# Row fetches shared out anew between ScalarE, SyncE and GpSimd, with 32 offsets in a load

## The chip, the core and the metric

The kernel runs on one core of a Trainium2 chip. The metric is the device time of one execution in microseconds (us); lower is better. A core has TensorE (PE), VectorE (DVE), ScalarE (ACT), GpSimd (POOL) and SyncE (SP), each with an instruction queue of its own; semaphores are all that orders one against another. ScalarE and SyncE can issue DMAs between their other instructions, and POOL issues the indirect ones.

## The reference

A graph layer over 12500 nodes and 200000 edges sorted by destination, with 128 features. In short:

```python
h = relu(layernorm(x))
w = edge_weight / segment_sum(edge_weight, dst)[dst]
feat = relu(h @ W_pool + b_pool)
neigh = segment_max(feat[src] * w[:, None], dst)
rst = h @ W1_self + neigh @ W1_neigh + b1
h2 = relu(rst / norm(rst))
neigh2 = segment_sum(h2[src] * w[:, None], dst) / deg
out = x + relu(h2 @ W2_self + neigh2 @ W2_neigh + b2)
```

What costs the time is `feat[src]` and `h2[src]`: for each of the 200000 edges a row of 512 bytes from a table in HBM, twice.

## The kernel before, in words

The edges lie on 128 partitions with 1563 steps each; step t of a phase handles one edge on every partition, 128 edges in all. Phase 1 works on the table `feat_tab` with a running maximum, phase 2 on `h_tab` with a running sum. Ahead of phase 1 the tables' first form is computed, and behind each phase stands a node stage that picks the ends of the runs out of the scan and makes the next table, or the output.

A step goes through three engines. Its 128 rows come into a tile; ScalarE multiplies them by the edge weights into PSUM (`multiply`, the activation in line 776), into one of two banks of four steps each (`scaled`, lines 440 to 442); VectorE combines them with the step before (`combine`, lines 962 to 986). Before each fourth multiply ScalarE waits until VectorE has combined the group of four that held the bank (line 775). SyncE stores the scan in blocks of 16 steps (line 539).

There are five ways by which a step's rows come:

- POOL gathers them with one indirect DMA (`edge_phase`, lines 643 to 651) into one of the NG = 16 slots of the tile `G`; from the seventeenth gather on it waits until the multiply that used the slot is done (line 649). `GORD` (line 107) lists the steps that are left to POOL: 1364 in phase 1 and 1411 in phase 2.
- ScalarE fetches them itself (`fetch_rows` and `fetch_row`, lines 732 to 751): at each step, ahead of the multiply, it issues on the mean RATE = 2.25 DMAs of one row (512 bytes) into the tile `GA`, so 128 rows take 56.9 steps. `ROWA` lists the 25 and 26 steps of the phases that get their rows so. The row's byte offset comes from a register, and the registers are filled RL = 16 at a time by a load from the tile `IX` (line 750).
- SyncE does the same (`fetch_rows`, lines 547 to 560): SB = 36 rows ahead of the store of each block of 16 steps, into the tile `GP`, with a load of 16 offsets in line 556. `ROWS_SP` lists 26 steps in each phase.
- In phase 1, 88 steps (`XAT`, every fifth from 128 to 563) have their rows of `x` loaded and projected on the spot, without a gather.
- 160 steps in 40 groups of four ("quads", `QUADS` in lines 31 to 34) are picked out of the table in SBUF by TensorE: VectorE writes a one-hot tile (`pick`, line 1061), and TensorE multiplies it into the table in six matmuls of 128x512 (`picks`, lines 1258 to 1260), 49 such picks for a quad. The quads stand from step 568 on in phase 1 and through all of phase 2.

The order on each engine is written out by hand: ScalarE goes step by step (fetches, wait, multiply), SyncE block by block (loads and stores of other tables, fetches, wait, store of the scan). `GA` and `GP` have two slots each; the first row of a fetched step waits until the step two before has been multiplied (lines 747 and 553), and a multiply waits for all 128 rows (lines 762 and 766). `row_step` (line 82) and `sync_step` (line 95) choose a fetched step far enough behind its last row.

Of the kernel before, what the change touches and what calls it, by code (L numbers as in the profile page):

```python
# [5 lines left out]
P = 128  # L6
# [5 lines left out]
TS = 1563  # L12
EP = TS * P
T = 16
NB = (TS + T - 1) // T
# [23 lines left out]
def quad_steps(u):  # L39

    phase, t, n = QUADS[u]
    t = (t + n + 25) // 4 * 4
    while t % 16 == 8 or phase == 0 and any(t + i in XAT for i in range(4)):
        t += 4
    return range(t, t + 4)
# [28 lines left out]
SCALAR_LAG = 6  # L74
PAT = {(QUADS[u][0], t): (u, i) for u in range(QN) for i, t in enumerate(quad_steps(u))}
RL = 16
NGS = 2
RATE = 2.25
STEPS = (SEQ, range(TS))


def row_step(phase, m):

    b = (STEPS[phase][int(P * (m + 1) / RATE)] + 8 + T - 1) // T
    return [t for t in range(T * b + 11, T * b + 7, -1) if phase or t not in XAT][0]


ROWA = [(phase, row_step(phase, m)) for phase in range(2) for m in range((25, 26)[phase])]
NRA = [len([1 for ph, t in ROWA if ph == phase]) for phase in range(2)]
AAT = {pt: m for m, pt in enumerate(ROWA)}  # L90
SB = 36
NGP = 2


def sync_step(phase, m):

    b = (P * (m + 1) + SB - 1) // SB + 1
    return [t for t in range(T * b + 8, T * b + 12) if (phase, t) not in AAT and (phase or t not in XAT)][0]


ROWS_SP = [(phase, sync_step(phase, m)) for phase in range(2) for m in range(26)]
NRP = 26
PAIR = {pt: m for m, pt in enumerate(ROWS_SP)}
ORDER = [{t: n for n, t in enumerate(steps)} for steps in STEPS]
assert all(t < TS and pt not in PAT for pt in ROWA + ROWS_SP for t in pt[1:])
FETCHED = set(ROWA) | set(ROWS_SP)
GORD = [(0, t) for t in SEQ if (0, t) not in PAT and (0, t) not in FETCHED] + \
# [32 lines left out]
def tiles_of(g):  # L140


    if g >= NGR:
        return range(NGR * GT + (g - NGR) * GT, NGR * GT + (g - NGR + 1) * GT)
    return range(g * GT, min(g * GT + GT, NT))


def steps_of(b):
    return range(b * T, min(b * T + T, TS))
# [31 lines left out]
def build(nc, x, src, srcq, srcr, dstx, ew, w_pool, b_pool, w1s, w1n, b1, w2s, w2n, b2, out):  # L181
# [8 lines left out]
    with ExitStack() as ctx:  # L190
        def sb(name, shape, dt=F32):
            return ctx.enter_context(nc.sbuf_tensor(name, shape, dt))
# [4 lines left out]
        def sem(name):  # L197
            return ctx.enter_context(nc.semaphore(name))
# [3 lines left out]
        G = sb("G", [P, NG, D])  # L202
        GA = sb("GA", [P, NGS, D])
        GP = sb("GP", [P, NGP, D])
        IX = sb("IX", [P, P], I32)
# [26 lines left out]
        at = [0]  # L232
# [109 lines left out]
        s_sst = [sem(f"s_sst{i}") for i in range(NS)]  # L342
        s_arow = [sem(f"s_arow{i}") for i in range(NGS)]
        s_prow = [sem(f"s_prow{i}") for i in range(NGP)]
        s_ixl = sem("s_ixl")
# [135 lines left out]
        def _(sp):  # L481
# [31 lines left out]
            def store_blocks(phase):  # L513
# [5 lines left out]
                for b in range(NB):  # L519
                    r = steps_of(b)  # L520
                    if (phase, b) in SOURCES:
                        load_sources(SOURCES[phase, b])
                    if phase == 0:
                        for g in own_groups(b - 3):
                            load_feat(g)
                        for g in own_groups(b - 1):
                            store_own1(g)
                    if phase:
                        for g in range(NGR):
                            if b == own_load_block(g):  # L530
                                load_nodes(g)
                            if b == own_store_block(g):
                                store_own(g)
                    fetch_rows(phase, b)
                    m = len(r) if b < NB - 1 else LAST
                    sp.wait_ge(s_cmb, phase * TS + r[0] + m)
                    if phase == 0:
                        sp.wait_ge(s_wc, b + 1)
                    sp.dma_start(tab[:, r[0]:r[0] + m, :], SR[phase][:, b % NS, 0:m, 0:w])\
                        .then_inc(s_sst[b % NS], 16)  # L540
# [4 lines left out]
            ahead = []  # L545

            def fetch_rows(phase, b):

                for q in range(SB * b, min(SB * (b + 1), P * NRP)):
                    k, p = phase * NRP + q // P, q % P  # L550
                    if p == 0 and k >= NGP:
                        ph, before = ROWS_SP[k - NGP]
                        sp.wait_ge(s_mul, ph * TS + before + 1)
                    if p % RL == 0:
                        ahead[:] = [sp.alloc_register(f"prow{k}_{p + r}") for r in range(RL)]
                        sp.load(ahead, IX[len(ROWA) + k:len(ROWA) + k + 1, p:p + RL])
                    at = sp.snap(ahead[p % RL], donate=True)
                    sp.dma_start(GP[p:p + 1, k % NGP, :].bitcast(U8),  # L558
                                 flat[phase][bass.ds(at, 4 * D)].rearrange("(a d) -> a d", a=1))\
                        .then_inc(s_prow[k % NGP], 16)  # L560

# [138 lines left out]
        def _(act):  # L700
# [29 lines left out]
            ahead = []  # L730

            def fetch_row(to, phase, reg, s):

                at = act.snap(reg, donate=True)
                act.dma_start(to.bitcast(U8), flat[phase][bass.ds(at, 4 * D)].rearrange("(a d) -> a d", a=1))\  # L735
                    .then_inc(s, 16)

            def fetch_rows(phase, t):

                if t not in ORDER[phase]:  # L740
                    return
                n = ORDER[phase][t]
                for q in [q for q in range(int(RATE * n), int(RATE * (n + 1))) if q < P * NRA[phase]]:
                    k, p = phase * NRA[0] + q // P, q % P
                    if p == 0 and k >= NGS:
                        ph, before = ROWA[k - NGS]
                        act.wait_ge(s_mul, ph * TS + before + 1)
                    if p % RL == 0:
                        ahead[:] = [act.alloc_register(f"arow{k}_{p + r}") for r in range(RL)]
                        act.load(ahead, IX[k:k + 1, p:p + RL])  # L750
                    fetch_row(GA[p:p + 1, k % NGS, :], phase, ahead[p % RL], s_arow[k % NGS])

            def multiply(phase, t):
                n = slot_of(phase, t)
                fetch_rows(phase, t)
                if (phase, t) in PAT:
                    u, i = PAT[phase, t]
                    act.wait_ge(s_pq, u + 1)
                    v = pT[0][:, i, :]
                elif (phase, t) in AAT:  # L760
                    k = AAT[phase, t]
                    act.wait_ge(s_arow[k % NGS], 16 * P * (k // NGS + 1))
                    v = GA[:, k % NGS, :]
                elif (phase, t) in PAIR:
                    k = PAIR[phase, t]
                    act.wait_ge(s_prow[k % NGP], 16 * P * (k // NGP + 1))
                    v = GP[:, k % NGP, :]
                elif n is None:
                    act.wait_ge(s_feat, NGR + XAT[t] // GT + 1)
                    v = XR[:, XAT[t], :]  # L770
                else:
                    arrived(act, s_g, n)
                    v = G[:, n % NG, :]
                if t % 4 == 0 and (phase or t >= 8):
                    act.wait_ge(s_cmb, phase * TS + max(t - 4, 0))
                act.activation(scaled(t), v, ACT.Copy, scale=EW[:, t:t + 1]).then_inc(s_mul, 1)  # L776
                if (phase, t) in TAKEN:
                    u = TAKEN[phase, t]
                    act.wait_ge(s_od, (u + 1) * NJ)
                    act.wait_ge(s_pq, u)  # L780
                    act.activation(ROWS[phase], picked(u), ACT.Copy).then_inc(s_ac, 1)
# [16 lines left out]
            for b in range(NB):  # L798
                r = steps_of(b)
# [28 lines left out]
            for g in range(NGR):  # L828
                r = tiles_of(g)
# [16 lines left out]
            for b in range(NB):  # L846
                for t in steps_of(b):
                    multiply(1, t)
                    split(1, t)
                    if t in OWN:  # L850
                        g = OWN[t]
                        if g < NGR:
                            n = len(tiles_of(g))
# [573 lines left out]
```

## Time and profile before

| | |
|---|---|
| time of the kernel, median of 3 runs | 3902.45 us (3900.16 to 3903.63) |
| the profiled execution | 3907.62 us |
| its span, from the first to the last instruction | 3905.9 us |
| busy: PE, DVE, ACT, POOL | 3314.4, 3001.7, 1433.6, 2906.9 us |
| row fetches of ScalarE | 3200 in phase 1, 3328 in phase 2 |
| row fetches of SyncE | 3328 in each phase |
| gathers of POOL | 1364 in phase 1, 1411 in phase 2 |

The profile is of one execution. Issuing a DMA, loading a register and waiting don't count as busy, so an engine that issues thousands of DMAs looks idler than its queue is. "Idle before, ended by issue" is idle time of an engine in which its queue was doing such things. In a row of the trace "ACTq" and "SPq" are the queues of ScalarE and SyncE themselves.

### The profile page before, as it was taken

The page shows a single profiled execution, that of the slowest core. Times are in us where ns is not written, and L with a number is a line of the kernel's source. Part 1 is how long each engine was busy: PE and PEld are TensorE (multiplying, and loading weights), DVE is VectorE, ACT ScalarE, POOL GpSimd, SP SyncE. Part 2 cuts the span into 40 slices and gives each one's busy share as a digit, 9 for nine tenths or more (in the row PEclk, how much of TensorE's full clock was granted, in tenths as well). Part 3 has the DMA queues.
Part 4 walks back from the last instruction along what each step waited for, and adds up shares of the span by engine and source line. Part 5 has one row for each costly group of instructions (what it writes and reads, how often), then busy time and mean ns, then how long its engine had stood idle before and what let it go on. Part 6 is the DMA issues. An engine that isn't in the chain of part 4 may idle for free.

```text
span 3905.9 us, 77790 instructions
## 1 busy us (share of the span) xinstructions
PE 3314.4 (85%) x15262; PEld 1709.8 (44%) x15531; DVE 3001.7 (77%) x6733; ACT 1433.6 (37%) x4020; POOL 2906.9 (74%) x3075
## 2 busy tenths in 40 slices
PE   4356664499999999997568999999999999999956
PEld 3254442244444444443323444444444444444424
DVE  6578886588888888887557788888888888888855
ACT  5345553333333333333453333333333333333321
POOL 7777776677777777777767777777777777777776
PEclk8566665699999999999778999999999999999977
DMA  6455333344444433333533444444444444444356
GB/s 204 129 167 145 118 119 106 114 126 121 118 123 123 116 113 126 113 117 119 144 112 115 129 122 126 128 126 128 126 131 123 126 129 124 130 120 134 113 157 192
DMA packets 295498, 503.29 MB, mean 129 GB/s; under 512 B 70564, under 2 KB 212644, under 8 KB 270180
## 3 DMA queue, kind: packets, MB, share of 16 engines
q1 hardware_dynamic: 184068, 294.22, 22.5%
q0 software_dynamic: 97888, 200.72, 20.0%
q10 hardware_dynamic: 13056, 3.37, 0.7%
q14 instruction: 364, 2.98, 0.2%
q8 instruction: 122, 2.00, 0.2%
HBM read 260.17 MB, written 237.86 MB: 128 GB/s over the span
## 4 chain that ended last, share of the span: by engine, by line
PE 26%; ACTq 21%; DMA 10%; issue 9%; POOL 8%; DVE 4%; DVEq 4%; ACT 4%; SPq 3%; POOLq 0%
ACTq L735 15%; DMA G<-h_tab,SRC 9%; ACTq L750 5%; POOL G L640 4%; PE pM L1259 4%; PE pM L1258 4%; PE pM L1260 4%; DVEq L977 3%; PE pR L1259 3%; POOL U L640 3%; PE pR L1260 3%; PE pR L1258 3%; PE pH L1232 2%; SPq L558 2%; DVE S L983 2%
## 5 line engine op out<-in xcount | busy, mean ns | idle before, releaser
L640 POOL DMA_INDIRECT G<-h_tab,SRC x1411 | 1334.4, 946 | 444.7 <-issue 291.2
L640 POOL DMA_INDIRECT G<-feat_tab,SRC x1364 | 1296.4, 950 | 447.0 <-issue 278.7
L776 ACT ACTIVATE pM<-G,EW 128x128 f32<-128x128 f32 x1440 | 532.8, 371 | 1087.4 <-issue 808.7
L1061 DVE TENSOR_SCALAR CP<-pH,kcode 128x1024 bf16<-128x1024 bf16 x1225 | 911.7, 744 | 2.9 <-PE pM L1260 0.4
L776 ACT ACTIVATE pT<-G,EW 128x128 f32<-128x128 f32 x1335 | 491.8, 370 | 882.4 <-issue 636.7
L1061 DVE TENSOR_SCALAR U<-pR,kcode 128x1024 bf16<-128x1024 bf16 x735 | 547.7, 745 | 19.9 <-PE pM L1260 8.1
L1232 PE MATMUL pH<-CP 128*128 128x98 bf16 x1563 | 299.0, 359 | 222.9 <-DVE CP L999 222.9
L1258 PE MATMUL pC<-CP,A 128*128 128x512 bf16 x1246 | 473.8, 380 | 9.6 <-DVE CP L1061 7.7
L1259 PE MATMUL pC<-CP,A 128*128 128x512 bf16 x1248 | 474.8, 380 | 4.7 <-DVE CP L1061 3.2
L1258 PE MATMUL pM<-CP,A 128*128 128x512 bf16 x1150 | 436.5, 380 | 8.5 <-DVE CP L1061 7.1
L1259 PE MATMUL pM<-CP,A 128*128 128x512 bf16 x1152 | 437.4, 380 | 1.4
L980 DVE SCALAR_TENSOR_TENSOR S<-S,C,pT 128x128 f32<-128x128 f32 x782 | 272.0, 348 | 210.4 <-ACT pT L776 128.0
L983 DVE SCALAR_TENSOR_TENSOR S<-S,M,pM 128x128 f32<-128x128 f32 x780 | 270.6, 347 | 180.0 <-ACT pM L776 108.8
L1260 PE MATMUL pC<-CP,U 128*128 128x512 bf16 x1069 | 406.2, 380 | 1.2
L983 DVE SCALAR_TENSOR_TENSOR S<-S,M,pT 128x128 f32<-128x128 f32 x782 | 271.2, 347 | 145.2 <-ACT pT L776 80.1
L980 DVE SCALAR_TENSOR_TENSOR S<-S,C,pM 128x128 f32<-128x128 f32 x780 | 271.4, 348 | 135.8 <-ACT pM L776 71.4
L1260 PE MATMUL pM<-CP,U 128*128 128x512 bf16 x986 | 374.4, 380 | 1.1
L1232 PEld LDWEIGHTS pH<-CP 128*128 128x128 bf16 x1563 | 221.3, 146 | 314.4 <-DVE CP L999 261.0
L1259 PE MATMUL pM<-U,A 128*128 128x512 bf16 x770 | 295.9, 384 | 17.6 <-DVE U L1061 16.5
L1258 PE MATMUL pM<-U,A 128*128 128x512 bf16 x765 | 294.1, 384 | 2.4 <-DVE U L1061 1.2
L1260 PE MATMUL pM<-U 128*128 128x512 bf16 x764 | 293.0, 383 | 0.7
L1259 PE MATMUL pR<-U,A 128*128 128x512 bf16 x671 | 259.1, 386 | 1.1 <-issue 0.2
(203 smaller groups left out, 4097.0 us busy)
## 6 DMA issues: line engine op xcount, KB each, us to landing
scan<-S SPq DMA_DIRECT2D x97, 1032.0 KB
scan<-S SPq DMA_DIRECT2D x97, 1024.0 KB
GP<-feat_tab SPq DMA_DIRECT2D x3328, 0.5 KB
GA<-h_tab ACTq DMA_DIRECT2D x3328, 0.5 KB
GP<-h_tab SPq DMA_DIRECT2D x3328, 0.5 KB
GA<-feat_tab ACTq DMA_DIRECT2D x3200, 0.5 KB
G<-h_tab,SRC POOLq DMA_INDIRECT x1411
G<-feat_tab,SRC POOLq DMA_INDIRECT x1364
```

The costliest lines, as they stand in the source:

```text
L640: pool.indirect_dma_start(out=dst, out_offset=None, in_=table, in_offset=bass.IndirectOffsetOnAxis(ap=idx, axis=0)).then_inc(s, 16)
L735: act.dma_start(to.bitcast(U8), flat[phase][bass.ds(at, 4 * D)].rearrange("(a d) -> a d", a=1))\
L750: act.load(ahead, IX[k:k + 1, p:p + RL])
L776: act.activation(scaled(t), v, ACT.Copy, scale=EW[:, t:t + 1]).then_inc(s_mul, 1)
L977: dve.drain()
L980: ins = dve.scalar_tensor_tensor(out=o, in0=prev, scalar=C[:, t:t + 1], in1=g, op0=ALU.add, op1=ALU.max)
L983: ins = dve.scalar_tensor_tensor(out=o, in0=prev, scalar=M[:, t:t + 1], in1=g, op0=ALU.mult, op1=ALU.add)
L1061: dve.tensor_scalar(HOT[phase][:, k % NHOT, :], sources(phase).bitcast(BF16), kcode[:, j:j + 1], None, ALU.is_equal).then_inc(s_o2, 1)
L1232: ins = pe.matmul(pH[:, 0:NT], LO[:, v, :, i % 8], HI[:, v, :, i % 8], start=(t == 0), stop=(t == TS - 1))
L1258: pe.matmul(picked(u), AB[:, v, 0, :], hot, start=(v == 0), stop=False)
L1259: pe.matmul(picked(u), AB[:, v, 1, :], hot, start=False, stop=False)
L1260: ins = pe.matmul(picked(u), low_tile(phase, v), hot, start=False, stop=(v == NT - 1))
```

## The change

ScalarE's rate is 2.75 rows for a step from step 600 of phase 1 on and in all of phase 2, and stays 2.25 before. SyncE's rate is 28 rows for a block in blocks 7 to 36 of phase 1 and 40 in all others. Both load 32 offsets at a time instead of 16. How many steps each engine fetches follows from the rates: 28 and 32 on ScalarE, 27 and 30 on SyncE; POOL's list becomes shorter by as many, 1360 and 1401 gathers.

```diff
 RL = 16
+RLA = 32
 NGS = 2
-RATE = 2.25
 STEPS = (SEQ, range(TS))
+RATE = [[2.25 if phase == 0 and t < 600 else 2.75 for t in STEPS[phase]] for phase in range(2)]
+OWED = [[int(sum(rate[:n])) for n in range(len(rate) + 1)] for rate in RATE]
+NRA = [len([n for n, t in enumerate(STEPS[phase]) if t < TS - 3 * T and OWED[phase][n] // P < OWED[phase][n + 1] // P])
+       for phase in range(2)]
...
 def row_step(phase, m):
 
-    b = (STEPS[phase][int(P * (m + 1) / RATE)] + 8 + T - 1) // T
+    n = min(n for n, owed in enumerate(OWED[phase]) if owed >= P * (m + 1))
+    b = (STEPS[phase][n] + 8 + T - 1) // T
...
-ROWA = [(phase, row_step(phase, m)) for phase in range(2) for m in range((25, 26)[phase])]
-NRA = [len([1 for ph, t in ROWA if ph == phase]) for phase in range(2)]
+ROWA = [(phase, row_step(phase, m)) for phase in range(2) for m in range(NRA[phase])]
 AAT = {pt: m for m, pt in enumerate(ROWA)}
-SB = 36
 NGP = 2
+RLP = 32
+PACE = [[28 if phase == 0 and 7 <= b < 37 else 40 for b in range(NB)] for phase in range(2)]
+DUE = [[sum(pace[:b]) for b in range(NB + 1)] for pace in PACE]
...
-    b = (P * (m + 1) + SB - 1) // SB + 1
+    b = min(b for b in range(NB + 1) if DUE[phase][b] >= P * (m + 1)) + 1
...
-ROWS_SP = [(phase, sync_step(phase, m)) for phase in range(2) for m in range(26)]
-NRP = 26
+NRP = [len([b for b in range(NB - 2) if DUE[phase][b] // P < DUE[phase][b + 1] // P]) for phase in range(2)]
+ROWS_SP = [(phase, sync_step(phase, m)) for phase in range(2) for m in range(NRP[phase])]
...
-                for q in range(SB * b, min(SB * (b + 1), P * NRP)):
-                    k, p = phase * NRP + q // P, q % P
+                for q in range(DUE[phase][b], min(DUE[phase][b + 1], P * NRP[phase])):
+                    k, p = phase * NRP[0] + q // P, q % P
...
-                    if p % RL == 0:
-                        ahead[:] = [sp.alloc_register(f"prow{k}_{p + r}") for r in range(RL)]
-                        sp.load(ahead, IX[len(ROWA) + k:len(ROWA) + k + 1, p:p + RL])
-                    at = sp.snap(ahead[p % RL], donate=True)
+                    if p % RLP == 0:
+                        ahead[:] = [sp.alloc_register(f"prow{k}_{p + r}") for r in range(RLP)]
+                        sp.load(ahead, IX[len(ROWA) + k:len(ROWA) + k + 1, p:p + RLP])
+                    at = sp.snap(ahead[p % RLP], donate=True)
...
-                for q in [q for q in range(int(RATE * n), int(RATE * (n + 1))) if q < P * NRA[phase]]:
+                for q in range(OWED[phase][n], min(OWED[phase][n + 1], P * NRA[phase])):
...
-                    if p % RL == 0:
-                        ahead[:] = [act.alloc_register(f"arow{k}_{p + r}") for r in range(RL)]
-                        act.load(ahead, IX[k:k + 1, p:p + RL])
-                    fetch_row(GA[p:p + 1, k % NGS, :], phase, ahead[p % RL], s_arow[k % NGS])
+                    if p % RLA == 0:
+                        ahead[:] = [act.alloc_register(f"arow{k}_{p + r}") for r in range(RLA)]
+                        act.load(ahead, IX[k:k + 1, p:p + RLA])
+                    fetch_row(GA[p:p + 1, k % NGS, :], phase, ahead[p % RLA], s_arow[k % NGS])
```

## Rows read from the trace of the kernel before

**Rows 1.** Line 640, POOL's gathers: count, ns min/median/max, first and last start in us.
```profile
L640 POOL DMA_INDIRECT G<-h_tab,SRC x1411: 941/947/962, 2002.3 to 3766.3; - x177
L640 POOL DMA_INDIRECT G<-feat_tab,SRC x1364: 941/947/3932, 115.0 to 1857.2; - x195
```

**Rows 2.** Timeline of POOL behind phase 2: start, duration, [idle before <-releaser].
```profile
3773.17 0.95 POOL L640 DMA_INDIRECT U<-scan,eidx  x1 [5.33 <-DMA scan<-S]
```

**Rows 3.** Waits of ACT from 470 to 725 us: us in total, times, longest.
```profile
ACT pT L776 <- DMA GP<-feat_tab: 30.4, 4, 13.7
```

**Rows 4.** Waits of POOL from 470 to 725 us.
```profile
POOL G L640 <- ACT pT L776: 38.9, 37, 14.0
```

**Rows 5.** Timeline of SyncE's queue in phase 1, one block of 16 steps.
```profile
666.14 16.25 SPq L558 DMA_DIRECT2D GP<-feat_tab  x36
...
682.95 7.24 SPq L558 DMA_DIRECT2D GP<-feat_tab  x14
```

**Rows 6.** Busy time of the multiplies (line 776) in two windows, with their count.
```profile
829.90:1777.70 947.80, 310.42 (x841) 0.98 0.40 120
...
2741.10:3681.30 940.20, 310.18 (x841) 1.00 0.44 127
```

**Rows 7.** Same windows: PE, PEld, DVE, ACT, POOL busy (x), PEclk, DMA share, GB/s.
```profile
829.90:1777.70 947.80, 942.30 (x4336) 462.35 (x4421) 797.79 (x1620) 325.38 (x906) 716.49 (x758) 0.98 0.40 120
2741.10:3681.30 940.20, 926.75 (x4320) 433.60 (x4407) 770.57 (x1564) 323.72 (x870) 710.57 (x753) 1.00 0.44 127
```

**Rows 8.** Waits of DVE from 2741.1 to 3681.3 us, for one of the two banks.
```profile
DVE S L983 <- ACT pM L776: 54.8, 48, 3.6
```

**Rows 9.** Timeline of ACT and its queue in phase 2: clean steps, and one with a load.
```profile
2702.11 0.37 ACT L776 ACTIVATE pM<-G,EW 128x128 f32<-128x128 f32 x1 [0.27 <-issue]
...
2702.75 0.37 ACT L776 ACTIVATE pM<-G,EW 128x128 f32<-128x128 f32 x1 [0.27 <-issue]
...
2703.70 0.37 ACT L776 ACTIVATE pM<-G,EW 128x128 f32<-128x128 f32 x1 [0.57 <-DMA G<-h_tab,SRC]
...
2705.67 0.34 ACT L776 ACTIVATE pT<-pT,EW 128x128 f32<-128x128 f32 x1 [0.30 <-issue]
2705.74 2.46 ACTq L735 DMA_DIRECT2D GA<-h_tab  x3
2708.26 0.34 ACT L776 ACTIVATE pT<-pT,EW 128x128 f32<-128x128 f32 x1 [2.24 <-issue]
```

**Rows 10.** Line 750, ScalarE's loads of 16 offsets.
```profile
L750 ACTq TENSOR_LOAD <-IX x408: 1182/1306/4092, 112.2 to 3671.4; - x136
```

**Rows 11.** Line 735, ScalarE's row fetches of phase 2.
```profile
L735 ACTq MOVE GA<-h_tab x3328: 29/29/29, 2003.1 to 3679.1; - x196
L735 ACTq DMA_DIRECT2D GA<-h_tab x3328: 213/214/1126, 2003.2 to 3679.2; - x196
```

**Rows 12.** Waits of ACT from 2741.1 to 3681.3 us, those not ended by issue.
```profile
ACT pT L776 <- DMA G<-h_tab,SRC: 79.3, 93, 2.2
ACT pM L776 <- DMA G<-h_tab,SRC: 55.7, 79, 1.6
ACT pM L776 <- DVE S L983: 17.1, 27, 1.6
ACT pT L776 <- DVE S L983: 15.2, 22, 1.9
```

**Rows 13.** Waits of ACT from 829.9 to 1777.7 us, those not ended by issue.
```profile
ACT pM L776 <- DVE S L980: 43.4, 44, 2.7
ACT pT L776 <- DVE S L980: 19.8, 23, 3.5
ACT U L781 <- PE pR L1260: 15.0, 7, 3.5
ACT U L781 <- PE pM L1260: 11.7, 5, 4.4
```

**Rows 14.** Window of phase 2: ACT's multiplies out of G, and POOL's gathers into it.
```profile
2002.00:3681.30 1679.30, 496.60 (x1339) 1269.20 (x1343) 0.98 0.43 125
```

## The prediction

> **What bounds the kernel now.** I read first who issues the gathers, then who waits in each stage, then one engine's cost for each step. The gathers of POOL are a metronome: in phase 2 the first of 1411 starts at 2002.3 us and the last at 3766.3 us [rows 1], which is 1.2511 us each with no hole anywhere, and the rows of the next stage start on POOL 6.9 us later [rows 2]. So phase 2 lasts as long as its gathers, and a gather less is worth 1.25 us as long as nobody else is slower. In phase 1 the 1364 gathers take 1742.2 us [rows 1] where 1363 x 1.2511 would be 1705.2: 37 us are lost. The stretch 470 to 725 us shows most of the loss: multiplies on ScalarE stood 30.4 us in four waits for GP, the tile that SyncE fetches [rows 3], and POOL then stood up to 14.0 us for a multiply to free a slot [rows 4]. The cause is on SyncE's queue: one block of 36 rows takes 16.25 us, and the next begins 16.81 us after this one did [rows 5], while POOL needs for a block there, where every fifth step has no gather, about 16 x 0.8 x 1.2511 = 16.0 us. SyncE falls back by 0.8 us a block until the multiply that wants its rows arrives first.
>
> Two stretches of 840 steps each, one late in phase 1 and one in phase 2 [rows 6], show who else is close. They take 947.8 and 940.2 us, so 1.128 and 1.119 us a step. TensorE is busy for all but 5.5 and 13.5 us of them [rows 7]; VectorE stands 54.8 us in the second for what ScalarE puts into one of the two banks alone [rows 8]. ScalarE looks idle (busy 324 us [rows 7]), but its queue is not: between its multiplies it issues row fetches.
>
> **What an edit costs on ScalarE.** Take a stretch of clean steps [rows 9]. A multiply with two rows behind it is followed by the next after 0.64 us (2702.11 to 2702.75), one with three after 0.95 us, so a row is 0.31 us; with three rows and a load of offsets it is 2.59 us, so a load costs 1.64 us in place, of which the load itself is 1.306 us at the median [rows 10]. Before: 0.64 + 0.25 x 0.31 = 0.718 us a step for 2.25 rows, and 2.25/16 = 0.1406 loads, 0.231 us: 0.948. The rest up to 1.119 is stalls of the queue (a row's issue takes 214 ns at the median and 1126 at most [rows 11], a load up to 4092 [rows 10]) and true waiting. The waiting is bounded by the rows: 167.3 us of idle ended by gathers or VectorE over 221 multiplies [rows 12], each with an ordinary gap of 0.27 or 0.57 us in it [rows 9], on the mean 0.345, so at most 91 us are waiting and ScalarE's own need is between 1.011 and 1.119 us a step. I take 1.05, nearer the low end, since clean steps alone add up to 0.948.
>
> After: half a row more a step is +0.155 us. Loads become 2.75/32 = 0.0859 a step, a saving of 0.0547 loads. If a load of 32 costs in place what one of 16 does, that is -0.090. Net +0.065: the need becomes 1.115 (1.076 to 1.184 by the bounds above).
>
> **The price of a load of 32** is in no row. It can't be less than that of 16, 1.306 us, since it does all that the shorter one did; if every register costs the same it is 2.61. In between: the sequencer writes a register with a MOVE in 29 ns [rows 11], and 16 more of those give 1.77. I take the low end, because 16 register writes at 29 ns make only 0.46 of the 1.306 us, so that most of it looks like one trip for the whole line of offsets, and because loads of one length spread little around the median apart from the few long ones.
>
> The row allows at most 1306/16 = 82 ns a register [rows 10]. The Trainium skill ("Runtime: NRT & Kernel Launch", section "Instruction fetch mechanics") speaks against the change with about 200 ns for each register of such a load, even in bulk; the trace disagrees, as 16 of them would then take 3.2 us, and by that rule 16 more would add 0.275 us a step, an estimate of some 640 us over the 2330 steps below. The Trainium skill ("DMA: Bandwidth & Descriptors", section "Latency and other measured facts") also gives a load a floor of about 600 ns; no run here shows it, and an estimate with it, 44 ns for each register, makes a load of 32 cost 2.0 us and the sum 140 us longer.
>
> **The change, part by part.** Fetched steps go from 25 + 26 to 28 + 27 in phase 1 and from 26 + 26 to 32 + 30 in phase 2, so the gathers go from 1364 to 1360 and from 1411 to 1401.
>
> Phase 1 up to step 600: SyncE's 28 rows a block cost 28/36 of 16.25 us and the store, 13.2 us, under the 16.0 of POOL, and its rows are in time; ScalarE keeps its rate and saves half its loads. The 30.4 us of waits for GP go; two gathers more fall in here (8 steps of SyncE instead of 10), +2.5. What is late next is POOL itself. **-28 us.** VectorE's waits for stores of the scan that the same late queue held up lie inside this time.
>
> Late phase 1 (steps 600 to 1515, 915 of them): a fetched step comes every 46.5 steps on ScalarE and every 51.2 on SyncE instead of 56.9 on both, 0.0059 gathers a step less, so POOL would go at 1.121 us. ScalarE needs 1.115 and hands over to VectorE through two banks of four steps, where both wait on each other: here 63.2 us over 67 multiplies end by VectorE and 26.7 us by TensorE's picks [rows 13], less 67 x 0.345, so 67 us or 0.08 a step are waiting now, and the need comes out at 1.05 again. A queue without margin doesn't lose all of that, nor nothing; I take half, 0.04: 1.155 us a step against 1.128, +24.7 us. ScalarE may fall behind before POOL feels it, as G has 16 slots; I credit 6 us. **+18 us.**
>
> Phase 2: rows are issued over 4096/2.75 = 1490 steps, and up to step 75 nothing is fetched yet and POOL alone paces. Over 1415 steps POOL would go at 1.112 us; ScalarE at 1.115 plus a hand-over of 0.025 (32.3 us over 49 multiplies [rows 12] less the ordinary gaps is 0.018 now): 1.14 against 1.119, +30. At 3681.3 us 1343 gathers had begun and 1339 had been multiplied [rows 14], so up to 12 slots, 15 us, of falling behind are free; I credit 10. **+20 us.** The last 73 steps fetch nothing, and ScalarE makes up its lag there.
>
> SyncE at 40 rows a block: the rows without loads are (16.25 - 2.25 x 1.3)/36 = 0.37 us, so 40 rows and 1.25 loads are 16.4 us and the store 0.56: 17.0 of the 17.9 to 18.1 us of a block. Nothing, as long as a load stays short; at 2.6 us a load it is 18.6 and late by 0.7 a block, but then ScalarE is later still. The wait ahead of a fetched step's first row, until its slot is free again, moves with the steps and costs nothing: by the code ScalarE multiplies a fetched step 19 to 34 steps after its last row is due, and the next one takes 46 to fill.
>
> Sum: -28 + 18 + 20 = +10 us. The profiled execution took 3907.6 us around its span of 3905.9, 5.2 over the median of the runs, so 3917.6 for it, and 3912.5 for the median; I say **3914**.
>
> **The rivals.**
> A, faster: ScalarE has the margin. If its need before was at the low bound of 1.011 to 1.02, it is 1.08 after and, with its hand-over, below POOL's 1.112. Then all gathers count, 14 x 1.25 = 17.5 us, with the 28: -45, so 3857. For it: the clean steps sum to 0.948. Against: VectorE already stands for ScalarE [rows 8]. It decides at a pace of 1.12 a step. Chance 0.27.
> Forecast, 0.36: its own range is 3885 to 3945, as half of either hand-over and of the need's uncertainty gives some 30 us.
> B, a middle price: 1.77 us a load adds 0.46 x 0.0859 = 0.040 us a step over 2330 steps, +93: 4005. For it: something must carry 16 more values. Chance 0.20.
> C, the load is paid by the register, or done in two pieces of 16, so that the change does not do what it says: +0.1125 a step, +262: 4175. For it: 82 ns a register is what the row would say if nothing else were in it. Against: a register's MOVE is 29 ns. Chance 0.17. The rule of the Trainium skill's page "Runtime: NRT & Kernel Launch" quoted above is this case with a higher price.
> D, TensorE takes over: with 5.5 us free in 840 steps of late phase 1 [rows 7], POOL's gain of 0.007 a step there is all that it leaves. It trims A by less than 5 us and is no case of its own.
>
> **How the numbers follow.** A measurement of this kernel can tell about 0.2%, 8 us, from no change. Faster: A's 0.25 and 0.05 of the forecast's, 0.30. Same: 0.12. Slower: the rest of the forecast, B and C, 0.58. The range runs from 3848, somewhat under A's value since all of the 37 us of phase 1 might go, to 4050, beyond B; C and the outer ends of A and B are left out, some 0.2.
>
> **What would show it.** Right: no wait for GP over 5 us before 800 us; the gathers of phase 1 end earlier but those of phase 2 no longer stand 1.251 us apart, with POOL waiting for multiplies; idle of multiplies ended by gathers nearly gone from phase 2; a load of 32 at about 1.3 us. Wrong: loads of 2 us or more (B, C), or gathers in phase 2 without holes (A).

## The result, and the profile after

The changed kernel takes **4103.4 us** (median of 8 runs, 4100.18 to 4109.78) against 3902.86 in the same session: ratio 1.0518, 95% interval 1.0506 to 1.0529. The forecast said 3914 with 4050 as its upper end: slower was the likelier sign, the size was out of the range.

Where it is lost, by the starts of ScalarE's multiplies in the two traces (span 3905.9 before, 4101.4 after; +195.5):

```
                                   before    after    difference   forecast
start to step 600 of phase 1        781.9    762.9       -19.0       -28
step 600 to the last of phase 1    1077.8   1147.2       +69.4       +18
between the phases                  145.6    146.4        +0.8
phase 2                            1763.5   1904.5      +141.0       +20
behind the last multiply's start    137.1    140.4        +3.3
us a step, steps 640 to 1480       1.1284   1.2212   (late phase 1)  1.155
                                   1.1193   1.2294   (phase 2)       1.14
```

The rows by line, after (line 756: ScalarE's loads of offsets; 562: SyncE's; 741 and 564: their row fetches; 646: POOL's gathers). Columns: count, ns min/median/max, first and last start in us:

```profile
L756 ACTq TENSOR_LOAD <-IX x240: 2130/2275/5771, 112.8 to 3876.4; - x120
...
L562 SPq TENSOR_LOAD <-IX x228: 2082/2182/4628, 112.6 to 3946.4; - x114
...
L741 ACTq DMA_DIRECT2D GA<-h_tab x4096: 213/214/1217, 2055.4 to 3889.6; - x196
...
L564 SPq DMA_DIRECT2D GP<-h_tab x3840: 227/228/10269, 2055.7 to 3959.1; - x192
...
L646 POOL DMA_INDIRECT G<-h_tab,SRC x1401: 938/944/962, 2053.6 to 3951.9; - x176
L646 POOL DMA_INDIRECT G<-feat_tab,SRC x1360: 938/944/3929, 114.4 to 1907.4; - x195
```

Three things stand here. A load of 32 takes 2.275 us at the median where one of 16 took 1.306 [rows 10]: the forecast had put it at the same price. One row issue of SyncE took 10.3 us, though its median is 228 ns. And the gathers of phase 2 are 10 fewer than in [rows 1] but lie 1.356 us apart (1898.3 us over 1400), not 1.251: POOL no longer sets the pace.

The waits of ScalarE in phase 2, steps 640 to 1480 (2848.8 to 3881.5 us): us in total, times, longest:

```profile
ACT pT L782 <- issue: 335.6, 377, 6.3
ACT pM L782 <- issue: 317.9, 374, 5.9
ACT pT L782 <- DMA GP<-h_tab: 22.6, 6, 8.4
ACT pT L782 <- DVE S L989: 18.6, 29, 4.8
ACT pM L782 <- DVE S L989: 15.2, 32, 0.9
ACT pM L782 <- DMA G<-h_tab,SRC: 0.6, 1, 0.6
```

The 135 us ended by gathers in [rows 12] have shrunk to 0.6, and 653.5 us end by "issue": ScalarE comes to its multiply late because its own queue was still issuing. VectorE's waits for it over the same steps, both banks (in [rows 8] one bank had 54.8):

```profile
DVE S L989 <- ACT pT L782: 113.3, 52, 9.5
DVE S L989 <- ACT pM L782: 78.2, 42, 4.4
```

The same steps as [rows 7], in windows (us; busy of PE, PEld, DVE, ACT, POOL; clock; DMA share; GB/s):

```profile
810.00:1835.80 1025.80, 948.37 (x4335) 454.61 (x4422) 795.97 (x1626) 324.53 (x906) 718.64 (x762) 0.99 0.40 110
2848.80:3881.50 1032.70, 947.36 (x4317) 429.67 (x4404) 769.51 (x1562) 324.60 (x870) 705.66 (x748) 0.99 0.41 115
```

Every engine does about the work that it did, in 1025.8 and 1032.7 us instead of 947.8 and 940.2; TensorE now has 77 and 85 us free. Nothing that counts as busy became slower, so the cause is to be looked for in what does not count: queues. The timeline of ScalarE and its queue, a stretch to set beside [rows 9]:

```profile
2866.07 0.37 ACT L782 ACTIVATE pM<-G,EW 128x128 f32<-128x128 f32 x1 [0.57 <-issue]
2866.14 0.52 ACTq L741 DMA_DIRECT2D GA<-h_tab  x2
2866.76 0.37 ACT L782 ACTIVATE pT<-G,EW 128x128 f32<-128x128 f32 x1 [0.32 <-issue]
...
2871.22 0.37 ACT L782 ACTIVATE pM<-G,EW 128x128 f32<-128x128 f32 x1 [0.57 <-issue]
2871.30 0.82 ACTq L741 DMA_DIRECT2D GA<-h_tab  x3
2872.17 0.37 ACT L782 ACTIVATE pM<-G,EW 128x128 f32<-128x128 f32 x1 [0.57 <-issue]
2872.24 3.33 ACTq L741 DMA_DIRECT2D GA<-h_tab  x3
2875.62 0.37 ACT L782 ACTIVATE pM<-G,EW 128x128 f32<-128x128 f32 x1 [3.09 <-issue]
```

A multiply with two rows behind it takes 0.69 us to the next (0.64 before), one with three 0.95 (as before). Three with a load take 3.45 us (2872.17 to 2875.62), so the load costs 2.50 in place, where it was 1.64.

### The profile page after: what moved, and what is told of

Same layout as the page of the kernel before. It is cut to its first block, busy times and chain, and to the rows that moved or that the text cites. A ratio compares the mean times of both kernels' runs of the same rounds, so it can differ in the third digit from the quotient of the medians.

```text
span 4101.4 us, 81004 instructions
## 1 busy us (share of the span) xinstructions
PE 3354.6 (82%) x15262; PEld 1702.4 (42%) x15531; DVE 2996.2 (73%) x6733; ACT 1430.0 (35%) x4020; POOL 2886.8 (70%) x3061
## 3 DMA queue, kind: packets, MB, share of 16 engines
q10 hardware_dynamic: 15360, 3.96, 1.3%
## 4 chain that ended last, share of the span: by engine, by line
ACTq 42%; issue 13%; DVE 6%; SPq 5%; DVEq 5%; ACT 5%; PE 5%; DMA 4%; POOL 3%; POOLq 0%
ACTq L741 30%; ACTq L756 11%; DVEq L983 4%; SPq L564 4%; DMA G<-feat_tab,SRC 2%; POOL U L646 2%; DVE S L989 2%; ACT pM L782 2%; ACT pT L782 2%; DVE S L986 2%; DMA GP<-h_tab 1%; POOL G L646 1%; PE pM L1206 1%; SPq L562 1%; PE pC L1265 1%
```

## The experiments

Three theories went into the first four. T: ScalarE's queue bounds, because a load costs 0.34 us and 0.061 for each register (from 1.306 and 2.275). R1: SyncE's rows come late. R2: more one-row DMAs in flight slow everything. E1 to E12 are the kernels by the numbers of their labels.

**E1, loads of 32 alone.** The kernel before, with `RL = 32` for `RL = 16`.

> The kernel before with 32 offsets a load on ScalarE and SyncE and nothing else. Theory T (ScalarE's queue is what bounds the changed kernel, and a load costs 0.34 us and 0.061 us for each register, as 1.306 us for 16 and 2.275 us for 32 give): ScalarE has margin here, so phase 2 stays at POOL's 1.251 us a gather; a block of SyncE gets 0.5 us shorter, its lag in phase 1 stays under a block, and most of the 30 us of waits for GP go: 3875 to 3885 us. Rival R1 (SyncE's lateness is the loss of the changed kernel): the same here. Rival R2 (a load of 32 holds up the queues or the DMA traffic by more than its own time, whatever the rates): slower than 3902, by 50 us or more.

3892.3 us, ratio 0.9974 (0.9964 to 0.9984). Half as many loads at 2.26 us each are a small gain, and no harm: what harms needs the higher rates. T's range ended 7 us too low.

**E2 and E3, half the registers.** The changed kernel; both engines (E2), or ScalarE alone (E3), load 16 offsets for each 32 rows and use each twice, so half of those rows are others than the reference's.

```
-    ahead[:] = [act.alloc_register(...) for r in range(RLA)]
-    act.load(ahead, IX[k:k + 1, p:p + RLA])
+    ahead[:] = [act.alloc_register(...) for r in range(RLA // 2)]
+    act.load(ahead, IX[k:k + 1, p:p + RLA // 2])
...
-fetch_row(..., ahead[p % RLA], ...)
+fetch_row(..., ahead[p % (RLA // 2)], ...)
```

> The changed kernel, but a load fills only 16 registers where the change fills 32, and each register serves two rows: the second half of a load's rows has the offsets of the first, so half of the fetched rows are the wrong ones and the output with them; the number of loads, rows and DMAs stays. T: this is the price of 1.306 us that the prediction took, so its own sum holds: 3914 us (3885 to 3945), and loads of 1.3 us. R1: about the same, as SyncE's loads are shorter too. R2 (more row DMAs slow everything, the price of a load is innocent): 4050 to 4103 us, as the traffic is the same.

> As the kernel in which a load fills half its registers, but on ScalarE alone; SyncE loads all 32. Half of the rows that ScalarE fetches are the wrong ones. T: ScalarE's queue is the bound, so nearly all comes back: 3914 to 3940 us. R1: SyncE is as late as in the changed kernel, so 4050 us or more, with waits for GP. R2: 4050 to 4103.

4065.6 us, ratio 1.0417 (1.0396 to 1.0438), and 4080.3, ratio 1.0454 (1.0433 to 1.0475). **T as the only cause fell here**: the load is back at 1.317 us and only 23 to 38 us come back. The timeline of SyncE's queue in E2 (start, duration, what, count) shows what stands behind it:

```profile
3153.46 14.76 SPq L564 DMA_DIRECT2D GP<-h_tab  x40
3168.27 0.35 SPq L545 DMA_DIRECT2D scan<-S  x1
3168.68 0.43 SPq L571 DMA_DIRECT2D U<-h_tab  x1
3169.21 22.09 SPq L564 DMA_DIRECT2D GP<-h_tab  x40
3191.35 0.36 SPq L545 DMA_DIRECT2D scan<-S  x1
3191.76 0.43 SPq L575 DMA_DIRECT2D own_tab<-F  x1
3192.29 19.67 SPq L564 DMA_DIRECT2D GP<-h_tab  x40
```

Forty rows take 14.76 us, and 22.09 or 19.67 when a second transfer (256 KB) went out ahead of them: single issues stand up to 15.1 us. In the waits of 2850 to 3700 us multiplies stand for these rows:

```profile
ACT pT L782 <- DMA GP<-h_tab: 73.5, 11, 12.4
```

**E4, the new rates with loads of 16.** `RLA = 16` and `RLP = 16` in the changed kernel.

> The changed kernel with 16 offsets a load, as before, at the new rates. T: a load of 16 costs 1.64 us in place and comes 0.172 times a step, 0.282 us, against 0.0859 x 2.61 = 0.224 us with 32: 0.058 us a step more over 2330 steps, +134: about 4237 us. If a load's price had been the same for both lengths it would be +328: 4430. R2: 4103, no change.

4210.7 us, ratio 1.0788 (1.0767 to 1.0810); the 480 loads take 1.317 us. With the rates kept, twice the loads cost 107 us more, near T's value and not R2's: the loads are on the path.

So both T and something in the row traffic had part. Theory Q: two limits of nearly the same height, ScalarE's queue and a ceiling on one-row DMAs of both engines together (about 4.3 a us, read from E2). The next four are the other corners.

**E5 and E6, SyncE's rows four to a DMA.** Every fourth offset, and the three table rows behind it with it (three of four of SyncE's rows are others than the reference's); E6 with ScalarE's half registers of E3 as well.

```
+    if p % 4:
+        continue
-    sp.dma_start(GP[p:p + 1, ...], flat[phase][bass.ds(at, 4 * D)]...(a=1))
+    sp.dma_start(GP[p:p + 4, ...], flat[phase][bass.ds(at, 16 * D)]...(a=4))
```

> The changed kernel, but SyncE brings its rows four to a DMA: every fourth offset, and the three table rows behind it with it, so three of four of its rows are others than the reference's. Its bytes and its loads stay, its DMA instructions fall to a quarter (7296 to 1824); ScalarE is as in the changed kernel. Theories: Q (two limits: ScalarE's own queue, 1.115 + 0.083 = 1.198 us a step, and beside it a ceiling on one-row DMAs of both engines together, about 4.3 a us = 1.22 us a step at 5.25 rows): the ceiling goes, ScalarE's queue stays, 4075 to 4103 us. R1 (only SyncE's lateness costs): 3870 to 3930. R2 (only the traffic of one-row DMAs costs): 3870 to 3930.

> As the kernel with SyncE's rows four to a DMA, and ScalarE loads 16 offsets for each 32 rows and uses each twice, so half of its rows are others than the reference's, too. Q: with the ceiling gone and the load back at 1.31 us, ScalarE needs about 1.15 us a step in place and the time is what the prediction's own sum gave, 3885 to 3945 us. A theory in which anything else of the change costs the 200 us (more rows through the multiply, other steps served by rows, less gathered by POOL): above 4000.

E5: 4132.0 us, ratio 1.0591 (1.0570 to 1.0612). E6: 3926.6, ratio 1.0053 (1.0038 to 1.0068). With the row traffic cut nothing is gained, some 29 us are even lost; with it cut and the load at its old price, the 200 us are gone, and the kernel stands near where the forecast's own sum had put it (its executions went from 3911 to 3931 us; the profiled one took 3912). With E3 this makes a square:

```
                                SyncE row by row    SyncE by fours
ScalarE loads 32 registers         4103 (after)        4132 (E5)
ScalarE loads 16 for 32 rows       4080 (E3)           3927 (E6)
```

Either limit alone holds the time above 4060; only lifting both frees it. The right column also takes three of four issues off SyncE's own queue; E10 and E9 tell that apart from a limit of both queues. E6's windows, to set beside those of after:

```profile
792.60:1771.70 979.10, 946.95 (x4429) 455.99 (x4428) 796.47 (x1626) 324.57 (x906) 720.35 (x764) 0.99 0.37 115
2736.80:3698.60 961.80, 939.05 (x4424) 432.11 (x4423) 772.38 (x1567) 324.52 (x869) 708.17 (x751) 1.00 0.41 124
```

979.1 and 961.8 us are 1.166 and 1.145 a step; the forecast had 1.155 and 1.14.

**E10, ScalarE's rows four to a DMA**, SyncE as changed (three of four of ScalarE's rows are others than the reference's).

> The changed kernel, but ScalarE brings its rows four to a DMA (every fourth offset and the three table rows behind it, so three of four of its rows are others than the reference's); its loads of 32 stay, SyncE is as in the changed kernel. ScalarE's DMAs fall from 2.75 to 0.69 a multiply, its queue has slack. Q: one-row DMAs fall to 2.5 a step, far under the ceiling, SyncE's issues stay short and nothing waits for its rows: 3840 to 3900 us. R1 (SyncE's own issues and loads are too many for its queue, whatever ScalarE does): its rows stay late, 4030 to 4100.

3897.1 us, ratio 0.9985 (0.9976 to 0.9995). R1 as the main cause falls: the same SyncE rows, all single, cost no 200 us when ScalarE's traffic is away. Part of R1 stands, though: in phase 2 the pace is 1.141, and the waits of 2850 to 3700 us have

```profile
ACT pT L784 <- DMA GP<-h_tab: 90.2, 11, 12.6
```

SyncE's timeline there shows why:

```profile
3200.42 16.92 SPq L564 DMA_DIRECT2D GP<-h_tab  x40
...
3217.84 16.34 SPq L564 DMA_DIRECT2D GP<-h_tab  x40
...
3234.63 0.42 SPq L571 DMA_DIRECT2D U<-h_tab  x1
3239.66 15.75 SPq L564 DMA_DIRECT2D GP<-h_tab  x40
```

Two blocks begin 17.42 us apart, the next 21.8: there one load, issued right behind the 256 KB of `U<-h_tab`, took 4.48 us. SyncE hardly waits for VectorE ahead of its store any more, 0.7 us from 2694 to 3650, where the kernel before had 32.6 from 2741 to 3681: at 40 rows a block SyncE's own queue has no slack, even alone.

**E7, E8, E9, E11: parts of the rates**, all with loads of 32 and SyncE's 28 rows in blocks 7 to 36.

```
        ScalarE late    SyncE elsewhere
E7         2.25              36
E8         2.25              40
E9         2.5               36
E11        2.75              36
after      2.75              40
```

> Only the early part of the change: ScalarE at 2.25 rows a multiply everywhere, SyncE 28 rows a block in blocks 7 to 36 of phase 1 and 36 elsewhere, both with loads of 32. Q: the waits for SyncE's rows in blocks 7 to 36 go (some 28 us by the prediction's first step, 19 in the changed kernel) on top of the 11 us that loads of 32 gave alone; one-row DMAs together stay at 4.5 a step or less: 3865 to 3885 us. If the waits in blocks 7 to 36 had another cause: 3890 to 3900.

> ScalarE at 2.25 rows a multiply everywhere; SyncE as in the changed kernel (28 a block in blocks 7 to 36, 40 elsewhere); loads of 32. 4.75 one-row DMAs a multiply. Q (ceiling of about 4.3 one-row DMAs a us): 4.75 needs 1.105 us a step, just under the 1.118 to 1.129 that the other limits set, so nothing is lost and three gathers fewer give little: 3873 to 3892 us. If SyncE's pace of 40 alone makes its rows late (R1): 3920 to 4030.

> ScalarE at 2.25, then 2.5 rows a multiply; SyncE 28, then 36 a block; loads of 32. Also 4.75 one-row DMAs a multiply, the quarter row more on the other engine. ScalarE's queue: 1.119 us a step in the kernel before in place, of which the 117 loads of 16 take 0.2006; loads of 32 at 2.67 us in place and 2.5 rows take 0.2086, and a quarter row more 0.08: about 1.13 to 1.15 with no slack left. Q: 3890 to 3930 us. If only the ceiling counts: as the kernel with SyncE at 40, 3873 to 3892.

> The changed kernel with SyncE at 36 a block where it has 40: only ScalarE's 2.75 rows and the loads are left of the late part. 5.0 one-row DMAs a multiply. Q: ScalarE's queue needs 1.20 to 1.23 a step whatever SyncE does, 4070 to 4103 us. If the ceiling alone set the changed kernel's time: 5.0 / 4.3 = 1.163 us a step, 3945 to 3970.

E7: 3884.0 us, ratio 0.9949 (0.9932 to 0.9965), **faster than both kernels**. E8: 3923.4, ratio 1.0055 (1.0038 to 1.0072). E9: 3935.7, ratio 1.0083 (1.0067 to 1.0100). E11: 4130.1, ratio 1.0587 (1.0569 to 1.0604). In E11 the ceiling is out of the way (4.04 rows a us, table below), so ScalarE's queue alone is enough for the whole loss. It is 27 us over after, and over its expectation; E5, the other kernel with SyncE relieved, is over it by 29. In both, an issue on ScalarE in phase 2 takes 251 to 252 ns on the mean, in the changed kernel 237. It is 236 to 240 in all kernels whose SyncE is behind there (E2, E3, E8, E9 and E12 too); why SyncE's backlog makes ScalarE's issues cheaper is open. E8 was a miss for Q, and inside R1's range: 40 rows on SyncE cost 39 us over E7 with ScalarE's rate untouched, where Q had seen no cost. E9 ends 6 us over its range, as late phase 1 goes at 1.171 us a step, with loads of 2.84 us on the mean there. E8's waits from 2850 to 3600 us:

```profile
ACT pT L782 <- DMA GP<-h_tab: 49.5, 7, 11.9
```

**E12, E2 with SyncE at 36**, to see whether the ceiling behaves as a rate.

> As the kernel in which both engines load 16 offsets for each 32 rows and use each twice (half of the rows are others than the reference's), with SyncE at 36 a block where that has 40: 5.0 one-row DMAs a multiply instead of 5.25, ScalarE's need about 1.145. Q with the ceiling as a rate: 5.0 / 4.3 = 1.163 us a step in late phase 1 and in phase 2, 3935 to 3970 us. If what stood behind that kernel's 1.23 us were not a rate of one-row DMAs but loads, registers or late steps: 4030 to 4070, as little is changed.

3963.5 us, ratio 1.0156 (1.0139 to 1.0173), inside Q's range: a quarter row a step less gave back 102 us of E2's, with nothing else touched, 1.170 and 1.187 us a step where 5.0/4.3 is 1.163. That fits a rate. By itself it would also fit SyncE's own queue, which has a tenth less to issue. E7 and E9 tell the two apart: SyncE's rates and loads are the same in both, and ScalarE's rate is up by a quarter row. SyncE's waits for VectorE ahead of its stores from 2750 to 3650 us, which are its slack, first in E7, then in E9:

```profile
SPq L545 <- DVE S L989: 55.9, 32, 4.0
SPq L545 <- DVE S L989: 1.5, 5, 0.4
```

Though the steps come more slowly in E9, SyncE's slack is gone, and its longest issue of a row took 12.1 us instead of 1.2. What ScalarE issues slows SyncE's issues: a limit that both queues share.

Summed up, steps 640 to 1480 of phase 2, from the records of the traces: the pace; of it the time in loads and in row issues on ScalarE's queue, and ScalarE's idle directly ahead of multiplies (about 0.075 is left where the queue never rests); one-row DMAs of both engines in a us; and the median time from a row's issue on ScalarE to its landing, 2300 to 3600 us:

```
            us/step   loads   issues   idle   one-row/us   landing us
before       1.119    0.200   0.591   0.124     4.00          2.8
after        1.229    0.232   0.652   0.096     4.27          8.5
E1           1.118    0.173   0.569   0.173     4.02          3.4
E2           1.230    0.135   0.657   0.190     4.27         11.2
E3           1.240    0.136   0.648   0.207     4.24          9.5
E4           1.276    0.247   0.712   0.065     4.11          1.5
E5           1.234    0.218   0.691   0.075     2.23          0.95
E6           1.145    0.127   0.696   0.074     2.40          0.97
E7           1.119    0.173   0.571   0.171     4.01          3.1
E8           1.157    0.203   0.533   0.218     4.09          5.3
E9           1.139    0.194   0.601   0.118     4.14          8.9
E11          1.236    0.220   0.693   0.075     4.04          1.7
E12          1.187    0.129   0.660   0.150     4.22         11.7
```

The column of idle tells who is full: E4, E5, E6 and E11 are full on ScalarE's queue with rows that land in under 2 us; E2, E3, E8, E9 and E12 have idle on ScalarE, and rows that land after 5 to 12 us. The changed kernel is close to both: idle 0.096 and 8.5 us.

The shared limit isn't one number. E11 and E4 ran at 4.04 and 4.11 rows a us and their rows landed after 1.7 and 1.5 us; at 4.09 and 4.14, in E8 and E9, it took 5.3 and 8.9. Steps come faster in the last two, and with them gathers; whether that sets the difference is not shown.

## Why the prediction was wrong, step by step

**What bounds the kernel before: held.** POOL's gathers with ScalarE's queue a few per cent behind. Its need of 1.05 a step was a little low: taking off the idle over that of a full queue (0.124 less 0.075 in phase 2), it was 1.07, and 1.09 late in phase 1.

**Half a row more, +0.155: held.** E11 against before, in phase 2: issues 0.102, the register moves 0.015 and the gaps of the queue about 0.03 more, 0.15 together.

**The price of a load of 32: the step that failed.** The text had its three values and took the low end, "the same as for 16", because 16 moves of a register at 29 ns made little of the 1.306 us. The move was the wrong neighbour: writing a register from a register says nothing of filling one from memory. Measured, 2.275 us: 0.061 for each register and 0.34 besides, nearer to paying by the register (C, 2.61) than to B (1.77). The loads were to fall from 0.231 to 0.141 us a step in place; the traces have, for the loads alone without the gaps around them, 0.200 before and 0.232 after, a rise. By the prediction's own working 0.97 us x 0.0859 x 2330 steps is +194, and its sum comes to 4108. That this is 5 us from the result doesn't show that the load was all: with it cheap, E3 still takes 4080.

The Trainium skill's floor of about 600 ns ("DMA: Bandwidth & Descriptors", section "Latency and other measured facts") gave 2.0 us in the prediction's estimate, on the right side of the choice; a line through the two lengths puts the fixed part of these loads lower, at 0.34 us; no run has a shorter load. The Trainium skill's 200 ns a register ("Runtime: NRT & Kernel Launch", section "Instruction fetch mechanics") is above the 61 of these loads, but it said the thing that mattered: a load in bulk is paid by the register.

**SyncE at 40 rows, "nothing": wrong, on the condition that the text itself named.** With the load at 2.18 us instead of 1.3, 17.0 us a block become 18.1, all of the 17.9 to 18.1 that there was. E10 has that limit nearly by itself, 1.141 us a step in phase 2 where E7 has 1.119. E8 puts the 40 rows at 39 us, part of it by the shared limit, as its rows land after 5.3 us.

**Not in the prediction at all: a ceiling on one-row DMAs.** The sum and the rivals took a row as 0.31 us of ScalarE's queue or 0.37 of SyncE's, whatever the other queue does. The kernel before already ran at 4.0 a us; the changed one asks for 5.25 a step, and at 1.14 us a step that is 4.6. By E2 and E12 the rate ends at 4.2 to 4.3. With the load cheap on ScalarE, this limit, and SyncE's own queue with it, is what stands between E2 or E3 and E6: 139 and 154 us.

**Phase 1 up to step 600, -28: right in kind, -19.** No multiply waits for GP between 470 and 725 us, against [rows 3]. Loads of 32 alone brought 15 (E1, 781.9 to 766.6), SyncE's 28 rows 6 more (E7, 760.9). E3, with ScalarE's loads cheap and nothing else changed, reaches step 600 at 746.0 where the changed kernel has 762.9: in this stretch, too, the loads of 32 ate part of the gain.

**The rivals.** B and C bracketed the price but each was a point; 2.275 lies in the gap between, and the upper end of 4050 left out C and most of that gap. With no row for the operation, both halves of the bracket should have weighed alike.

**The signs named.** No wait for GP over 5 us before 800 us, POOL waiting for multiplies in phase 2 and hardly any idle ended by gathers there (0.6 us) came. The gathers of phase 1 did not end earlier: their last starts at 1907.4 us, before at 1857.2 [rows 1]. Loads of 2 us or more, the sign of being wrong, came.

## What to carry to other kernels

When a change replaces many short operations by fewer long ones, price the long one by its size until a row says otherwise; halving the count of loads won 11 us at the old rates and could not pay for half a row more. The small DMAs of these two queues share a limit: add up both queues, and look at the time from issue to landing. Here a sign stood in the trace before the change, 2.8 us at 4.0 rows a us, against 0.95 at 2.2 (E5); the rate alone does not tell, as E11 has 1.7 us at 4.04.

## What the runs showed of the hardware

**A load of registers costs more the more of them it fills**: 1.306 us at the median for 16 and 2.275 for 32 on ScalarE (2.18 on SyncE), with 1.31 to 1.32 and 2.21 to 2.29 on ScalarE in all kernels. The 0.061 and 0.34 us are a line through these two lengths; no other was run. On the mean a load takes more, 2.71 us in the changed kernel's phase 2: of the 125 loads after 2100 us, the 19 that start within 1 us of a large transfer's issue on SyncE take 4.5 us at the median, the others 2.27.

**One-row DMAs of both queues together end near 4.3 a us** beside this kernel's other traffic: over steps 640 to 1480 no kernel passed 4.34 (E2 in phase 1), and from 4.1 on the rows of some landed late. The profile's pages show it as packets that take longer, queue 10 being ScalarE's rows (packets, MB, share of 16 engines' span); first the changed kernel:

```profile
q10 hardware_dynamic: 15360, 3.96, 1.3%
```

and E5, with the same rows of ScalarE, and SyncE's four to a DMA:

```profile
q10 hardware_dynamic: 15360, 3.96, 0.5%
```

1.3% of 16 engines over 4101.4 us is 111 ns for each of 7680 rows; 0.5% over 4123.5 is 43. The same packets took 2.6 times as long while SyncE sent its rows singly, with as many bytes in both. Single rows alone do not make it: E4, single on both queues at 1.276 us a step, has 0.7% of 4211.1 us, 61 ns. There are two packets for a row, one of 512 bytes and one of 4.

The Trainium skill ("DMA: Bandwidth & Descriptors", section "Why a DMA increments its semaphore by 16 and not by 1") says that on trn2 a DMA from SyncE or ScalarE uses the lowest-numbered k of the 16 DMA engines, with k picked from the slowest dimension of its patterns. Read so, a single row that stays one piece would go through one engine, the same for every row, and four rows through four of them. The two packets a row agree with k = 1, and E10's eight packets for a DMA of four rows (15360 for 1920 on queue 10) with k = 4. No run here shows which engine a packet went through, so whether the ceiling is that engine or the making of descriptors stays open; E5 and E6 cut both.

**Issues of a row can stand long behind a large transfer on the same queue**: up to 15.1 us in E2, where the median is 228 ns, right behind the 256 KB of `U<-h_tab`. It takes the other queue's rows as well: with the same transfers and the same 40 rows, but ScalarE's four to a DMA, none took over 1.3 us (E10).
